# First stage of a two-layer graph kernel: all turning of the matrix on VectorE, 2 KB loads, three of eight pairs in fp32, low halves on GpSimd

**Profile.** The page is one execution under the profiler, slowest core; times in us unless marked ns, Lnnn a source line. Parts: engine busy times, 40 slices in busy tenths (PEclk is TensorE's granted clock), DMA queues, the critical chain, the costliest instruction groups (busy, mean ns, idle before and its releaser), DMA issues.

```text
span 2834.5 us, 51384 instructions
## 1 busy us (share of the span) xinstructions
PE 2645.1 (93%) x21061; PEld 2404.0 (85%) x21061; DVE 2490.9 (88%) x3141; ACT 2017.0 (71%) x2115; POOL 569.9 (20%) x440
## 2 busy tenths in 40 slices
PE   7898888888888988869999999999999999999998
PEld 5677777777676777759999999999999999999998
DVE  6787877878777878789999999999999999999995
ACT  5555555555555555568888888888888888888885
POOL 0000000000000000012223333332233333332232
PEclk9999999999999999979999999999999999999999
DMA  9999999999999999944444455444444455445441
GB/s 270 236 243 230 236 234 237 234 239 238 233 230 229 231 228 240 230 176 180 178 175 168 172 185 185 183 171 184 174 176 168 176 185 185 179 174 184 171 174 59
DMA packets 366970, 565.44 MB, mean 199 GB/s; under 512 B 17424, under 2 KB 255120, under 8 KB 333968
## 3 DMA queue, kind: packets, MB, share of 16 engines
q1 hardware_dynamic: 358800, 541.19, 67.2%
q0 software_dynamic: 7936, 20.98, 2.3%
HBM read 553.72 MB, written 8.39 MB: 198 GB/s over the span
## 4 chain that ended last, share of the span: by engine, by line
PE 56%; DVE 0%; POOL 0%; issue 0%; DVEq 0%; POOLq 0%
PE ps L908 33%; PE ps L898 12%; PE ps L899 6%; PE ps L896 4%; DVE t L208 0%; DVE t L201 0%; DVE edge L793 0%; POOL o L730 0%; POOL out_x L733 0%; POOL rstd L727 0%; DVE y L823 0%; DVE st L828 0%; DVE shift L799 0%; POOL ve L723 0%; DVE mv L832 0%
## 5 line engine op out<-in xcount | busy, mean ns | idle before, releaser
L908 PE MATMUL ps<-Haug,pt 128*128 128x129 f32 x8192 | 1019.9, 277 | 0.0
L908 PEld LDWEIGHTS ps<-Haug,pt 128*128 128x128 f32 x8192 | 955.8, 191 | 4.6
L201 DVE SCALAR_TENSOR_TENSOR t<-r_wide,sr_cols,t 128x2048 f32<-128x2048 f32 x256 | 592.7, 2337 | 0.0
L898 PE MATMUL ps<-ident,t 128*128 128x128 f32 x3072 | 567.1, 279 | 13.8 <-DVE shift L799 13.8
L380 ACT CAST ah<-ps 128x512 fp32r<-128x512 f32 x576 | 336.5, 585 | 299.8 <-PE ps L561 276.2
L573 PE MATMUL ps<-ah,xh 128*128 128x512 f32 x1024 | 470.0, 459 | 83.6 <-DVE al L466 83.6
L899 PE MATMUL ps<-shift,edge 128*128 128x128 bf16 x3072 | 546.6, 219 | 0.0
L195 ACT ACTIVATE t<-r_wide,leak_cols 128x2048 f32<-128x2048 f32 x256 | 512.5, 2003 | 1.1 <-PEq L215 1.1
L746 ACT ACTIVATE pt<-ps 128x1024 f32<-128x1024 f32 x384 | 393.2, 1024 | 125.3 <-PE ps L899 125.3
L898 PEld LDWEIGHTS ps<-ident,t 128*128 128x128 f32 x3072 | 432.7, 141 | 46.8 <-DVE shift L799 14.2
L208 DVE CUSTOM_DVE_ANT_0 t<-a_ring,t,high 128x2048 f32<-128x2048 f32 x192 | 450.4, 2346 | 11.1 <-DVE high L208 11.1
(11 more groups left out here) (73 smaller groups left out, 2399.4 us busy)
## 6 DMA issues: line engine op xcount, KB each, us to landing
a_ring<-in_adj SPq DMA_DIRECT2D x400, 1024.0 KB, 6.7
a_ring<-in_adj SPq DMA_DIRECT2D x448, 256.0 KB, 8.5
xg<-in_x POOLq DMA_DIRECT2D x16, 256.0 KB, 6.0
hg<-in_L_gnn_h POOLq DMA_DIRECT2D x16, 256.0 KB, 8.9
x_scratch<-x POOLq DMA_DIRECT2D x16, 256.0 KB, 8.1
x1r<-x_scratch POOLq DMA_DIRECT2D x64, 64.0 KB, 2.7
out_x<-o POOLq DMA_DIRECT2D x64, 64.0 KB, 4.1
Haug<-in_x SPq DMA_DIRECT2D x9, 256.0 KB, 6.4
```

Of the source, the lines that this page charges most:

```text
L201: dve.scalar_tensor_tensor(out=t[e][:, chunk(c)], in0=r_wide[:, chunk(c)], scalar=sr_cols[:, bass.ds(i, 1), 0], in1=t[e][:, chunk(c)], op0 ...
L898: pe.matmul(to, t[e][:, col:col + P], ident[:, :], is_transpose=True, start=True, stop=False)
L908: last = pe.matmul(ps[:, OUT + e, 0:HC], pt[:, q % 2, n * P:(n + 1) * P], Haug[:, blk, :], start=(blk == 0), stop=(blk == NB - 1))
```

**Old kernel.**

| what | value |
|---|---|
| median of three runs | 2839.61 us |
| profiled execution | 2836.17 us, span 2834.5 us |
| PE, PEld busy | 2645.1 us (93%), 2404.0 us (85%) |
| DVE, ACT, POOL busy | 2490.9 us (88%), 2017.0 us (71%), 569.9 us (20%) |
| DMA, whole span | 565.44 MB in 366970 packets, mean 199 GB/s |

**Reference program.**

```python
x1 = layernorm(x + (0.9 * (adj @ x) + 0.1 * h))            # first layer
H = x1 @ W.T + b
s, r = H @ a_s, H @ a_r
e = leaky_relu(adj * s + adj * r.T, 0.2)
att = softmax(where(adj > 0, e, -9e15), axis=1)            # second layer
out = layernorm(x1 + att @ H)
```

**Change tried.** Every block is now turned by VectorE. A unit of loads is 256 rows by 2048 columns, brought by eight transfers in pieces of 2 KB; the ring of loads is doubled, and r's wide copy lies in half of it after the stage. The work goes in pairs of two column blocks by 256 rows, eight to a unit. Of eight pairs five are split: ScalarE casts the high half, GpSimd subtracts for the low half, and for each block one product of 512 columns (high of x by high and low side by side) and one of 256 (low of x by high) are made; the two halves of the product's columns are summed by VectorE at the group's end. The other three pairs are multiplied in fp32, with neither halves nor casts. r is spread over the partitions at the end of the stage, by TensorE into four banks in turn and from there by ScalarE and VectorE. The stores of x1 and the loads of x and h rows move from GpSimd's queue to SyncE's.

The diff, cut to its core:

```diff
+    QUADS = P // Q
+    HALVES = 2
+    UR = BANK // HALVES
+    MS = UR // Q
+    WQ = 512
+    QUARTERS = N // (QUADS * WQ)
+    SBLOCKS = WQ // Q
+    UNITS = QUARTERS * HALVES
+    PAIRS = SBLOCKS // 2
+    SPOTS = UNITS * PAIRS
+    KINDS = "SFSSFSFS"
+    assert len(KINDS) == PAIRS and KINDS[0] == "S"
+    SPLITS, FULLS = KINDS.count("S"), KINDS.count("F")
+    S_BLOCKS, F_BLOCKS = 2 * SPLITS, 2 * FULLS
+    S_SPOTS, F_SPOTS = UNITS * SPLITS, UNITS * FULLS
+    VT, WT, TB = 4, 3, 5
...
+    adj_squares = adj.rearrange("(g u m r) (l q w) -> g l u q r m w", u=HALVES, m=MS, r=Q, q=QUADS, w=WQ)
+    x_squares = x.rearrange("(l q s w) f -> l q w s f", q=QUADS, s=SBLOCKS, w=Q)
...
+        a_ring = sb("a_ring", [P, RING * MS * WQ])
+
+        square_slot = a_ring[:, :].rearrange("p (s m w) -> p s m w", s=RING, m=MS)
+        r_wide = a_ring[:, 0:N]
...
+                def unit_load(g, u):
+                    n = g * UNITS + u
+                    if n >= RING:
+                        sp.wait_ge(v_turned, (n - RING + 1) * PAIRS)
+                    for m in range(MS):
+                        sp.dma_start(square_slot[:, n % RING, m, :], adj_squares[g, u // HALVES, u % HALVES, :, :, m])\
+                            .then_inc(slot_in[n % RING], 16)
...
+                def lo(g, k):
+                    i = s_spot(g, k)
+                    pool.wait_ge(hi_done, i + 1)
+                    pool.tensor_tensor(ab[:, i % TB, :, 1, :], vt[:, i % VT], ab[:, i % TB, :, 0, :], ALU.subtract)\
+                        .then_inc(lo_done, 1)
...
                 def hi(g, k):
-
-                    last = k - TB if k >= TB else max(j for j in range(NB) if buf(j) == buf(k)) - NB
-                    wait(act, multiplied, g * NB + last + 1)
-                    if kinds[k] == "T":
-                        act.wait_ge(turned, g * T_BLOCKS + nth[k] + 1)
-                        act.copy(ah[:, buf(k)], ps[:, nth[k] % TURN_BANKS]).then_inc(hi_done, 1)
-                    else:
-                        act.wait_ge(v_turned, g * V_BLOCKS + nth[k] + 1)
-                        act.copy(ah[:, buf(k)], vt[:, nth[k] % 2]).then_inc(hi_done, 1)
+                    i = s_spot(g, k)
+                    act.wait_ge(v_turned, g * SPOTS + k + 1)
+
+                    if i >= TB:
+                        act.wait_ge(multiplied, spot_of_s(i - TB) + 1)
+                    act.copy(ab[:, i % TB, :, 0, :], vt[:, i % VT]).then_inc(hi_done, 1)
...
-                def lo(g, k):
-                    dve.wait_ge(hi_done, g * NB + k + 1)
-                    whole = ps[:, nth[k] % TURN_BANKS] if kinds[k] == "T" else vt[:, nth[k] % 2]
-                    dve.tensor_tensor(al[:, buf(k)], whole, ah[:, buf(k)], ALU.subtract).then_inc(lo_done, 1)
...
+                def turn_squares(g, k):
+
+                    n = g * UNITS + k // PAIRS
+                    if k % PAIRS == 0:
+                        dve.wait_ge(slot_in[n % RING], 16 * MS * (n // RING + 1))
+                    if is_split(k):
+                        i = s_spot(g, k)
+                        wait(dve, lo_done, i - VT + 1)
+                        to = vt[:, i % VT]
+                    else:
+                        i = f_spot(g, k)
+                        if i >= WT:
+                            dve.wait_ge(multiplied, spot_of_f(i - WT) + 1)
+                        to = wt[:, i % WT]
+                    w = first_s(k) * Q
+                    dve.transpose(to.rearrange("p s (m r) -> p s m r", r=Q),
+                                  square_slot[:, n % RING, :, w:w + 2 * Q].rearrange("p m (s w) -> p s m w", s=2))\
+                        .then_inc(v_turned, 1)
...
+                def sum_prod(g):
+                    dve.wait_ge(prod_moved, g + 1)
+                    dve.scalar_tensor_tensor(out=prod[:, :, :], in0=prod_banks(g)[:, :, 1, :], scalar=1.0 - MIX,
+                                             in1=prod[:, :, :], op0=ALU.mult, op1=ALU.add).then_inc(prod_summed, 1)
...
-                def turn(g, k, odd):
-                    c, n = nth[k] // BPL, nth[k] - TURN_BANKS
-                    slot = slot_of("T", c, odd)
-                    if nth[k] % BPL == 0:
-                        pe.wait_ge(slot_in[slot], 16 * slot_loads("T", c, g, odd))
-
-                    wait(pe, lo_done, (g - (n < 0)) * NB + step_of["T"][n] + 1)
-                    for a in range(SUB):
-                        j = (nth[k] % BPL) * P
-                        last = pe.transpose(ps[:, nth[k] % TURN_BANKS, a * P:(a + 1) * P],
-                                            load_slot[:, slot, a, j:j + P], ident[:, :])
-                    last.then_inc(turned, 1)
...
                 def multiply(g, k):
-                    pe.wait_ge(lo_done, g * NB + k + 1)
-                    if isinstance(g, int) and g == 0 and k in first_step:
-
-                        pe.wait_ge(xl_done, piece_order.index(first_step.index(k)) + 1)
-                    if k == 0:
-                        wait(pe, prod_moved, g)
-                    cols = slice(x_block[k] * P, (x_block[k] + 1) * P)
-                    pe.matmul(ps[:, PROD], xh[:, cols], ah[:, buf(k)], start=(k == 0), stop=False)
-                    pe.matmul(ps[:, PROD], xl[:, cols], ah[:, buf(k)], start=False, stop=False)
-                    pe.matmul(ps[:, PROD], xh[:, cols], al[:, buf(k)], start=False, stop=(k == NB - 1))\
-                        .then_inc(multiplied, 1)
+                    unit, p = divmod(k, PAIRS)
+                    l, u = divmod(unit, HALVES)
+                    bank = (g % 2) * HALVES + u
+                    if g == 0 and u == 0 and p == 0:
+                        pe.wait_ge(xl_done, l + 1)
+                    if l == 0 and p == 0:
+                        wait(pe, prod_summed, g - 1)
+                    end = (k // PAIRS) // HALVES == QUARTERS - 1 and p == PAIRS - 1
+                    s0 = first_s(k)
+                    if is_split(k):
+                        i = s_spot(g, k)
+                        pe.wait_ge(lo_done, i + 1)
+                        for s in range(2):
+                            pe.matmul(ps[:, bank], xh[:, l, s0 + s], ab[:, i % TB, s].rearrange("p k n -> p (k n)"),
+                                      start=(l == 0 and p == 0 and s == 0), stop=False)
+                            last = pe.matmul(ps[:, bank, 0:UR], xl[:, l, s0 + s], ab[:, i % TB, s, 0], start=False,
+                                             stop=(end and s == 1))
+                    else:
+                        i = f_spot(g, k)
+                        pe.wait_ge(v_turned, g * SPOTS + k + 1)
+                        for s in range(2):
+                            last = pe.matmul(ps[:, bank, 0:UR], xf[:, l, s0 - S_BLOCKS + s], wt[:, i % WT, s], start=False,
+                                             stop=(end and s == 1))
+                    last.then_inc(multiplied, 1)
...
                 def turn_r(g):
 
                     pe.wait_ge(heads_moved, g + 1)
-                    wait(pe, r_moved, g)
+                    if g >= 4:
+                        pe.wait_ge(r_moved[g % 2], (g - 4) // 2 + 1)
+                    if g == 0:
+                        pe.wait_ge(v_turned, (GROUPS * UNITS - 2) * PAIRS)
+                        pe.wait_ge(prod_summed, GROUPS - 1)
                     for a in range(SUB):
-                        last = pe.transpose(ps[:, M2, a * P:(a + 1) * P],
-                                            sr[:, a, 1:2].broadcast_to([P, P]), ident[:, :])
+                        last = pe.transpose(ps[:, R_BANKS[g % 4], a * P:(a + 1) * P],
+                                            sr_cols[:, g * SUB + a, 1:2].broadcast_to([P, P]), ident[:, :])
                     last.then_inc(r_turned, 1)
...
+                for g in range(4):
+                    turn_r(g)
+                turn_prod(GROUPS - 1)
+                for g in range(4, GROUPS - 1):
+                    turn_r(g)
+                turn_x1(GROUPS - 1)
+                heads(GROUPS - 1)
+                turn_r(GROUPS - 1)
```

More of the change, by code:

```diff
@@ L47, in gnn_kernel @@
     GROUPS = N // BANK
-    JW = 512
-    LOADS = N // JW
-    BPL = JW // P
     RING = 4
[L52 to L71, removed]
-    Q = 32
-    assert GROUPS % 2 == 0
+    Q = 32
+    QUADS = P // Q
[14 more added lines that the diff above has]
+    VT, WT, TB = 4, 3, 5
+    assert UNITS % RING == 0 and GROUPS % 2 == 0
     TILES = NB
@@ L119, in gnn_kernel @@
         leak_cols = sb("leak_cols", [P, NB])
-        r_wide = sb("r_wide", [P, N])
         one = sb("one", [P, 1])
         Haug = sb("Haug", [P, NB, HC])
-        a_ring = sb("a_ring", [P, RING * SUB * JW])
-        square_slot = a_ring[:, :].rearrange("p (s m w) -> p s m w", s=RING, m=BANK // Q)
+        a_ring = sb("a_ring", [P, RING * MS * WQ])
+        square_slot = a_ring[:, :].rearrange("p (s m w) -> p s m w", s=RING, m=MS)
+        r_wide = a_ring[:, 0:N]
         with ExitStack() as place:
```

(231 more changed lines are left out.)

46 lines of the change are left out of this document (12 added, 34 removed).

**After the run.** New time over old: 1.5246, so slower.

| kernel | time | profiled execution | first product of the second stage starts at |
|---|---|---|---|
| before | 2840.48 us median of 4 (2825.95 to 2846.52) | span 2834.5 us | 1252.8 us |
| after | 4329.75 us median of 4 (4326.84 to 4330.6) | span 4328.9 us | 2748.2 us |

The ratio is 1.5246, with a 95% interval of 1.5194 to 1.5298: the kernel became slower by about 1,490 us. The second stage begins 1495.4 us later and lasts as long as before, so the whole loss lies in the first stage.

The account below looks back on a forecast made before the run. TensorE, VectorE, GpSimd and transfers were taken to lie within some 10% of each other, with waits and tail making the first stage 895 us; 2,840 - 1,255 + 895 = 2,480 us, range 2,410 to 2,610.

Parts of the forecast that it names:

- The term for the loads: First stage: with every piece at 2 KB, the matrix's 268 MB needs 730 us at best pace, 800 to 880 expected.
- pieces under 2 KB: First stage before: three quarters of packets were this small, at 228 GB/s; longer pieces could move about 367 GB/s.
- GpSimd's subtraction: First stage: 640 subtractions, perhaps no faster than VectorE's 0.66 us; at up to 1.3 us, 832 us in all, they keep up.
- the turn: First stage, VectorE: transposing all 1,024 pairs at 0.70 us takes 719 us, plus some 80 us of side work.
- the cast: First stage, ScalarE: casting 640 pairs at 0.62 us each takes 400 us.
- TensorE's 6.5 us a unit: First stage: five split and three full pairs make 6.5 us a unit, 832 us for 128 units.
- A pair multiplied in fp32: First stage, TensorE: a full pair takes near 1.0 us, from about 0.26 us per 129-column fp32 product in the second stage.
- a split pair: First stage, TensorE: 0.7 us, losing its transposes and half a product in each split block.
- The rival named: First stage: GpSimd at 2.0 us a subtraction, stage 1,280 us, kernel 2,865; no own chance, slower by over 1% had 0.04.

**Why the prediction was wrong.**

The prediction forecast 2,480 us (2,410 to 2,610), with a chance of 0.93 for faster. The kernel took 4329.75 us, about 1,490 more than before.

**The main cause.** The new transfers of the matrix ran on four of the 16 DMA engines, because of the form of their list and not because of their size. The change had folded four transfers, one to each quarter of the partitions, into one whose source is listed as 4 column quarters x 32 rows x 512 columns. In the trace their share of the DMA engines is 0.28 at 105 GB/s, where the kernel before had 0.95 at 228. With the same eight transfers of 256 KB in the same 2 KB pieces, but each listed as 32 rows, the share was 1.07 and the kernel took 2864 us in its fastest run (median of four 2922) instead of 4330; listed as 8 rows, in sixteen transfers of 128 KB, 0.55 and 3144 us. The share per engine, if 4, 8 and 16 carry the transfer, is 0.070, 0.069 and 0.067. The trace does not name single DMA engines, but its packets count them: on average 4.1, 8.0 and 15.9 pieces of 2 KB were under way at a time.

**The step that failed.** The term for the loads. The prediction took their pace from the second stage, where a share of 0.48 moves 176 GB/s, scaled it to 367 GB/s at a full share, and put the 268 MB of the matrix at 800 to 880 us. That rate belongs to transfers listed as 128 rows, and was carried over to a list that begins with 4. What the loads took instead is the first stage itself, about 2,750 us: from 400 to 2400 us VectorE was idle 1458.7 us before its turns, all of it put down to the loads. Comparing the two kernels' loads would have shown it: before, a loop over the quarters made four transfers, each beginning with 32 rows; after, the quarter is the first dimension of one transfer.

**The piece size was not the whole of the load's cost either.** The prediction blamed pieces under 2 KB for the 228 GB/s of before. With all pieces at 2 KB and all 16 engines busy, eight transfers to 32 partitions each, with the quarters one after the other (0, 0, 1, 1, 2, 2, 3, 3), moved 221 GB/s, no more than before. Putting the quarters in the order 0, 2, 1, 3, so that a transfer to the lower 64 partitions is followed by one to the upper 64, raised this to 281 GB/s and took the kernel to 2684 us. Reading neighbouring instead of distant memory, in the old order, left it at 222 GB/s and 2914 us. So the limit is not in the memory read but goes with the order in which SBUF is filled. That it is the halves, and not merely a change of quarter from one transfer to the next, was not tried by itself.

The order 0, 2, 1, 3 gave 27% by rate (281 against 221 GB/s) with 256 KB and 15% (273 against 238) with 128 KB. The 221 is from that version's slowest run; by the fastest the order saved 180 of 2864 us. How much of the kernel before's 228 GB/s was due to its own loads to 32 partitions was not tried.

**What held.** GpSimd's subtraction, for which the prediction allowed up to 1.3 us, took 1.29; the turn 0.67 to 0.68 us against the 0.70 used; the cast 0.62. TensorE's 6.5 us a unit was close too: with sixteen transfers in the order 0, 2, 1, 3 it took 6.1 us for a unit in a stretch without a wait, its clock granted at 1.00. The parts were less right than the sum. A pair multiplied in fp32 took about 0.7 us and not 1.0, and a split pair 0.7 to 0.9. The split pair does not lose half a product, as the prediction has it: it still passes 1,536 columns, as the same elements did before. The rival named, a GpSimd slowed to 2.0 us, did not come true (its 128-element operation of before took 2.40 us in the median of 64, and 0.80 us in the last tile, with VectorE idle): the kernel came out slower for a reason that the prediction had not named. Nor did TensorE set the time, though its clock was granted at a mean of 0.68 from 300 to 1300 us: it was busy 423 of 1000 us there, with its idle time ended by GpSimd and, through it, by the loads.

**What the change is worth with its transfers mended.** With sixteen transfers of 128 KB in the order 0, 2, 1, 3 the kernel took 2681 us, 0.9411 of before (0.938 to 0.9441), about 165 us less; the forecast was 360 less. The rest, some 200 us, is still mostly VectorE waiting for loads (194.4 us in the 600 from 400 to 1000): at 273 GB/s the 268 MB alone need about 980 us, where the prediction had 800 to 880. There a piece of 2 KB took 84 ns, as with the four engines, and no longer the 151 ns of the old order, and SyncE issued a transfer every 0.5 us; so its issuing, about 1,020 us for the stage, is the likely limit. Eight transfers in the same order need half the issues and took the same 2684 us, at a full share and 124 ns a piece. Neither limit was tried by itself.

**What to carry to other kernels.**

Before a rate is carried from one transfer to another, compare the lists of both sides, the first dimension above all: folding four transfers into one can take three quarters of the DMA engines away (4.1 pieces under way at a time here, against 15.9 with the same size listed as 32 rows). Idle engines beside a low DMA share (0.28 here, with VectorE waiting for loads) are the sign. A full share at a low rate (1.07 at 221 GB/s, where another order moved 281) points past the DMA engines. Then the order in which the partitions are filled counts too: 0, 2, 1, 3 instead of 0, 0, 1, 1, 2, 2, 3, 3 was worth 180 us here.

**What the hardware showed that was not expected.**

Beside GpSimd's subtractions, one VectorE operation that reads two SBUF tiles doubled: the mixing of x and h, 128 x 512, took 681 ns before (400 to 1200 us) and 1495 ns after (400 to 2400 us).

```profile
L472 DVE SCALAR_TENSOR_TENSOR xhg<-hg,xg 128x512 f32<-128x512 f32 x10 | 6.8, 681 | 0.0
...
L464 DVE SCALAR_TENSOR_TENSOR xhg<-hg,xg 128x512 f32<-128x512 f32 x12 | 17.9, 1495 | 0.0
```

The turns, with one input, did not: 702 ns before, 682 after. At 12 such operations in 2000 us, beside 1458.7 us of waiting, this cost nothing that shows. No run varied it, and its cause was not shown.
